# x0 transposed on VectorE in 32 by 32 squares instead of on TensorE

**Trace summary.** The page is one execution under the profiler, slowest core; times in us unless marked ns, Lnnn a source line. Parts: engine busy times, 40 slices in busy tenths (PEclk is TensorE's granted clock), DMA queues, the critical chain, the costliest instruction groups (busy, mean ns, idle before and its releaser), DMA issues.

```text
span 1302.2 us, 20785 instructions
## 1 busy us (share of the span) xinstructions
PE 1261.8 (97%) x5424; PEld 1010.1 (78%) x5424; DVE 1024.7 (79%) x2694; ACT 1053.6 (81%) x3555; POOL 984.2 (76%) x871
## 2 busy tenths in 40 slices
PE   0899999999999999999999999999999999999999
PEld 0677877778787777787787877777878777777777
DVE  3789888888728888898845888898882789888970
ACT  2688988889738999999846888898992889888891
POOL 7678888889718888888854888888882688888570
PEclk9999999999999999999999999999999999999999
DMA  5722222122211222222212122222220222222100
GB/s 163 206 70 70 70 69 59 46 50 64 68 46 24 70 70 70 71 70 70 62 15 65 47 50 51 69 69 71 70 70 6 66 70 71 69 57 54 33 1 1
DMA packets 135116, 81.18 MB, mean 62 GB/s; under 512 B 98325, under 2 KB 103509, under 8 KB 134742
## 3 DMA queue, kind: packets, MB, share of 16 engines
q1 hardware_dynamic: 124758, 77.22, 20.9%
q0 software_dynamic: 10240, 2.64, 2.5%
HBM read 73.24 MB, written 3.94 MB: 59 GB/s over the span
## 4 chain that ended last, share of the span: by engine, by line
PE 94%; POOL 2%; SPq 2%; DMA 1%; issue 1%; ACT 0%; DVE 0%; DVEq 0%
PE y_ps L429 22%; PE y_ps L430 22%; PE y_ps L433 22%; PE gram_ps L442 5%; PE y_ps L450 4%; PE x_ps L407 4%; PE x_ps L408 4%; PE x_ps L410 4%; POOL rows L349 2%; PE pair_ps L450 1%; PE y_ps L470 1%; PE x_ps L419 1%; SPq L280 1%; DMA blocks<-x0t 1%; PE y_ps L457 1%
## 5 line engine op out<-in xcount | busy, mean ns | idle before, releaser
L573 ACT ACTIVATE sums<-y_ps,x0t 128x128 f32<-128x128 f32 x3072 | 864.2, 400 | 61.5 <-PE y_ps L433 48.3
L367 POOL TENSOR_TENSOR sums<-sums 128x512 f32<-128x512 f32 x512 | 665.6, 1300 | 224.9 <-ACT sums L573 202.3
L678 DVE SCALAR_TENSOR_TENSOR sums<-y_ps,x0t,sums 128x128 f32<-128x128 f32 x2048 | 575.5, 344 | 135.0 <-PE y_ps L433 86.2
L429 PE MATMUL y_ps<-k_hi,x_hi 128*128 128x512 f32 x1280 | 544.5, 425 | 0.8 <-ACT x_hi L544 0.8
L430 PE MATMUL y_ps<-k_lo,x_hi 128*128 128x512 f32 x1280 | 507.6, 397 | 0.0
L433 PE MATMUL y_ps<-k_hi,x_lo 128*128 128x512 f32 x1280 | 507.1, 396 | 0.0
L349 POOL DMA_INDIRECT rows<-in_tables,idx x320 | 311.7, 974 | 58.6 <-issue 51.7
L429 PEld LDWEIGHTS y_ps<-k_hi,x_hi 128*128 128x128 f32 x1280 | 241.2, 188 | 64.3 <-ACT sums L573 1.3
L430 PEld LDWEIGHTS y_ps<-k_lo,x_hi 128*128 128x128 f32 x1280 | 242.0, 189 | 60.8
L433 PEld LDWEIGHTS y_ps<-k_hi,x_lo 128*128 128x128 f32 x1280 | 241.4, 189 | 59.0 <-DVE x_lo L663 0.4
L658 DVE TENSOR_TENSOR pair_lo<-pair_ps,pair_hi 120x512 fp32r<-120x512 f32 x217 | 148.1, 683 | 51.0 <-PE x_ps L410 49.9
(11 more groups left out here) (51 smaller groups left out, 439.9 us busy)
## 6 DMA issues: line engine op xcount, KB each, us to landing
pair_hi<-x_rows SPq DMA_DIRECT2D x224, 240.0 KB
xa<-x_rows SPq DMA_DIRECT2D x32, 240.0 KB
rows<-in_tables,idx POOLq DMA_INDIRECT x320
blocks<-x0t SPq DMA_DIRECT2D x256, 10.0 KB
x_rows<-rows SPq DMA_DIRECT2D x192, 20.0 KB, 1.7
gram<-in_k_t SPq DMA_DIRECT2D x1, 2560.0 KB, 11.7
k_sb<-in_k_t SPq DMA_DIRECT2D x1, 2560.0 KB
w_sb<-in_w_z SPq DMA_DIRECT2D x1, 768.0 KB
```

Source lines behind the costliest of these rows:

```text
L367: nc.gpsimd.tensor_tensor(total, total, more, ALU.add).then_inc(terms_added, 1)
L429: nc.tensor.matmul(ps[:, :], x1_hi[:, g % 2, n], k1_hi[:, k], start=True, stop=False)
L573: ins = nc.scalar.activation(term(j, place(s), r), y[:, o], ACT.Copy, scale=x0t[:, g % 2, j, m:m + 1])
L678: ins = nc.vector.scalar_tensor_tensor(term(j, 0, r), y[:, o], x0t[:, g % 2, j, m:m + 1], term(j, 0, r), ALU.mult, ALU.add)
```

**Starting point.**

- time, median of 3 runs (lowest, highest): 1306.45 us (1304.73, 1307.32)
- the profiled execution: its time, its span: 1303.95 us, 1302.2 us
- TensorE matmul busy: 1261.8 us (97%)
- VectorE, ScalarE, GpSimd busy: 1024.7 (79%), 1053.6 (81%), 984.2 us (76%)
- chain of work that ended last: TensorE 94% of the span
- TensorE's waits for `xa` from DMA, at transposes: 29.0 us in 2 times, the longest 26.6
- TensorE's wait for `blocks` from DMA, at the Gram product: 1.9 us, once
- all its other listed waits together: 7.5 us
- granted TensorE clock, mean: 0.999 of full speed
- 128 transposes, from 26.6 to 1204.5 us: median 265 ns each

**Computes.**

```python
e = jnp.stack([tbl_m[ids[:, m]] for m in range(40)], axis=1)      # 1024 x 40 x 16
x = x0 = e
for k in (k0, k1, k2):                                           # 128x40x40, 128x128x40, 128x128x40
    x = jnp.einsum('bhd,bmd,ohm->bod', x, x0, k)
    outputs.append(jnp.sum(x, axis=-1))
h = jnp.concatenate([jnp.concatenate(outputs, axis=1), dense_ctx], axis=1)
h = jnp.maximum(h @ W_top1 + b_top1, 0.0)
h = jnp.maximum(h @ W_top2 + b_top2, 0.0)
y = h @ W_top3                                                   # 1024 x 1
```

**Modification.**

`x0t` is made by one VectorE transpose a group, at slot 27, which works on squares of 32 by 32. Its source is a new tile `xq`, filled by eight more DMAs a group from the array in HBM, issued by SyncE behind the loads of `xa` and `pair_hi` and ahead of the filling of `blocks`. The four TensorE transposes a group, the ScalarE copy and the identity go. The last field dimension of `x0t` is padded from 40 to 64. The wait for the bank moves to the first matmul of the first layer.

```diff
-X0T_SLOT = 2
+X0T_SLOT = 27
-        ident = sb("ident", [PR, PR])
+        xq = sb("xq", [128, 2, NT, 32])
-        x0t = sb("x0t", [128, 2, NT, M])
+        x0t = sb("x0t", [128, 2, NT, 64])
...
+            def load_xq(g):
+                if g > 0:
+                    sp.wait_ge(x0t_ready, g)
+                at = slice(g * GB, (g + 1) * GB)
+                for half, (first, fields) in enumerate(((0, 32), (32, M - 32))):
+                    r = x0_rows[first:first + fields, at, :].rearrange("m b d -> m (b d)"
+                                                                       ).rearrange("m (j q i) -> q m j i", q=4, i=32)
+                    for q in range(4):
+                        sp.dma_start(xq[32 * q:32 * q + fields, half], r[q]).then_inc(xq_loaded, 16)
...
             load_x0(0)
+            load_xq(0)
             load_ids(2)
             store_rows(1)
             load_x0(1)
+            load_xq(1)
...
                     load_x0(g + 2)
+                    load_xq(g + 2)
                 if g + 1 < NG:
                     load_blocks(g + 1)
...
             def first_layer(g, c):
-                if c == 0:
-                    pe.wait_ge(x0t_ready, g + 1)
+                if c == 0 and g > 0:
+                    pe.wait_ge(z0_ready, g)
...
-            def transpose_x0(g):
-
-                if g > 0:
-                    pe.wait_ge(z0_ready, g)
-                pe.wait_ge(xa_loaded, (g + 1) * 16)
-                for j in range(NT):
-                    ins = nc.tensor.transpose(x1_ps[:, j * PR:(j + 1) * PR], xa[:, j * 128:(j + 1) * 128],
-                                              ident[:, :])
-                ins.then_inc(x0t_made, 1)
...
-                nc.scalar.activation(x0t[:, g % 2], transposed[:, :, :, 0], ACT.Copy).then_inc(x0t_ready, 1)
...
+            def transpose_x0(g):
+
+                dve.wait_ge(xq_loaded, (g + 1) * 8 * 16)
+                if g > 1:
+                    wait_taken(dve, ("y", g - 2, VEC[-1]))
+                    wait_taken(dve, ("y", g - 2, SCA[-1]))
+                    dve.wait_ge(blocks_loaded[g % 2], dmas(g - 2, TB))
+                nc.vector.transpose(x0t[:, g % 2].rearrange("n j (h i) -> n h j i", i=32), xq[:, :, :, :]
+                                    ).then_inc(x0t_ready, 1)
...
                     if g + 1 < NG and s in PAIR_SLOTS:
                         pair_products(g + 1, PAIR_SLOTS.index(s))
+                    if g + 1 < NG and s == X0T_SLOT:
+                        transpose_x0(g + 1)
...
             low_pair(0, NP - 1)
+            transpose_x0(0)
             low_x1(0)
             sum_x1(0)
```

More of the change, by code:

```diff
@@ L203, in cin_tower @@
         rows_stored = [sem(f"rows_stored{e}") for e in range(2)]
-        xa_loaded, zeroed = sem("xa_loaded"), sem("zeroed")
+        xa_loaded, xq_loaded, zeroed = sem("xa_loaded"), sem("xq_loaded"), sem("zeroed")
         rot_loaded = [sem(f"rot_loaded{c}") for c in range(NP)]
@@ L219, in cin_tower @@
         x1_hi_ready, x1_lo_ready, z0_ready = sem("x1_hi_ready"), sem("x1_lo_ready"), sem("z0_ready")
-        x0t_made = sem("x0t_made")
         x0t_ready = sem("x0t_ready")
@@ L279, in load_blocks @@
                     n = slice(b * D, (b + 1) * D)
-                    sp.dma_start(blocks[n, g % 2, :, b, 0:M], x0t[n, g % 2]).then_inc(blocks_loaded[g % 2], 16)
+                    sp.dma_start(blocks[n, g % 2, :, b, 0:M], x0t[n, g % 2, :, 0:M]).then_inc(blocks_loaded[g % 2], 16)
             def store_rows(g):
@@ L298, in _ @@
             sp.wait_ge(zeroed, 3)
-            for r in range(RC):
-                at = slice(r * M, (r + 1) * M)
-                sp.dma_start(ident[at, at], identity).then_inc(small_loaded, 16)
             store_rows(0)
             load_x0(0)
+            load_xq(0)
             load_ids(2)
@@ L383, in _ @@
                              ).then_inc(blocks_zeroed, 1)
-            pool.wait_ge(small_loaded, (1 + RC) * 16)
+            pool.wait_ge(small_loaded, 16)
             pool.wait_ge(blocks_zeroed, 1)
@@ L491, in group @@
                             gram_of_tile(g - 1, j + 2)
-                    if g + 1 < NG and s == X0T_SLOT:
-                        transpose_x0(g + 1)
                     if g + 1 < NG and s in P_SLOTS:
@@ L511, in group @@
                             make_out(q)
-            pe.wait_ge(small_loaded, (1 + RC) * 16)
-            transpose_x0(0)
             pe.wait_ge(w0_hi_ready, 1)
@@ L605, in group @@
                         keep_xa(g + 1)
-                    if g + 1 < NG and s == X0T_SLOT:
-                        keep_x0t(g + 1)
                     if g + 1 < NG and s in HI_SLOTS:
@@ L624, in _ @@
             keep_xa(0)
-            keep_x0t(0)
             for c in range(NP):
@@ L707, in group @@
                         sum_x1(g + 1)
-            nc.vector.memset(ident[:, :], 0.0).then_inc(zeroed, 1)
+            nc.vector.memset(xq[:, 1], 0.0).then_inc(zeroed, 1)
             nc.vector.memset(w1d_sb[:, :], 0.0).then_inc(zeroed, 1)
```

**After the run.** New time over old: 0.9879, so faster.

| | before | after |
|---|---|---|
| median, 4 runs each | 1305.59 us | 1289.62 us |
| lowest to highest | 1303.68 to 1307.32 | 1289.06 to 1290.94 |
| ratio, 95% interval | | 0.9879 (0.9862 to 0.9897) |
| the profiled execution, its span | 1303.95, 1302.2 us | 1289.06, 1287.3 us |

The change makes the kernel 16.0 us faster. The prediction was 1297.5 us with a range of 1291 to 1305.5: the right way, half of the gain, and the time lies outside the range.

The account below looks back on a forecast made before the run. The prediction took TensorE's own stream to bound the kernel. From 1306.45 us it took off 11.5 for the transposes and 0.4 for the early wait, and added 3 for the start: 1297.5 us, range 1291 to 1305.5.

Parts of the forecast that it names:

- TensorE sets the pace, so time comes back only where its stream gets shorter: Whole run: TensorE is 97% busy, the chain that ended last is 94% TensorE, and it waits for almost nothing after the start.
- The transposes cost 0.37 us a group, 11.5 us in all: TensorE, first transpose to the next slot's matmul, 45.07 to 45.44: 0.37 us saved in each of 31 groups, 11.5 us.
- VectorE's transpose takes 0.35 to 0.7 us and vanishes in a gap of 0.75 us: VectorE at slot 27: one added transpose of 256 elements a partition, 0.35 to 0.7 us, hidden in 0.75 us of idle.
- The rival: Square transpose takes 1.5 us; 0.75 us reaches TensorE in each of 31 groups, about 1320 us; slower had chance 0.10.
- 0.4 us come back at the first group's wait for `xa`: Start, ahead of group 1's transposes: the 2.33 us wait mostly turns into a wait for a bank, saving 0.4 us.
- The new loads delay the first `blocks` and cost 3 us: Start: group 1's eight new DMAs precede the first filling of `blocks`; up to 5 us, part hidden, taken as 3 us.
- the sum itself: Whole kernel: 1306.45 - 11.5 - 0.4 + 3 = 1297.5 us, with 0.80 for faster.

**Why the prediction was right in direction and half of the gain short.**

The gain is 16.0 us (1305.6 to 1289.6) and has two causes. **The main cause is the one forecast: four transposes a group are gone from the stream of TensorE, which sets the pace.** With these alone taken out (so that `x0t` doesn't hold x0), the kernel before took 1295.7 us against 1304.8, 0.71% less; put back into the changed kernel they cost 11.9 us. **The second was not in the forecast at all: the change moved the weights of the second layer in SBUF by 544 bytes, from an address 32 over a multiple of 64 bytes to a multiple of 128, and that is worth 4.7 to 6.1 us of the time behind the start.** (Byte 121056 is 96 over a multiple of 128.) The kernel before with its tiles at the new addresses and not one instruction changed took 1297.7 us against 1304.8, 0.47% less. The two effects add up to 1.18%, and the measured change is 1.21%.

The steady part, from the second Gram product of group 0 to the last of all, shows it without the scatter of the start. "An ordinary group" is the time from a group's second Gram product to that of the next, as a mean of 20 groups that hold no third layer and no engine that is late; within a trace they lie within 0.06 us of each other. The last column is the mean distance from one second-layer matmul to the next, over some 3,100 pairs of neighbours under 0.26 us apart.

| kernel | transposes on TensorE | the weights' address | steady part, us | an ordinary group, us | matmul to matmul, ns |
|---|---|---|---|---|---|
| before | yes | 32 over 64 | 1196.07 | 35.60 | 234.1 |
| before, only later tiles moved by 32 bytes | yes | 32 over 64 | 1195.52 | 35.58 | 234.1 |
| before, all tiles where the change has them | yes | multiple of 128 | 1191.38 | 35.43 | 232.7 |
| before, only the weights moved by 32 bytes | yes | multiple of 128 | 1189.99 | 35.38 | 232.1 |
| changed, with transposes on TensorE as well | yes | multiple of 128 | 1191.38 | 35.43 | 232.7 |
| before, transposes left out | no | 32 over 64 | 1186.12 | 35.18 | 234.2 |
| changed, at the old addresses | no | 32 over 64 | 1186.22 | 35.18 | 234.2 |
| changed | no | multiple of 128 | 1181.18 | 34.99 | 232.4 |

An ordinary group is 0.42 us shorter by the removal (35.60 to 35.18) and 0.19 us by the address on top (35.18 to 34.99), 0.61 in all.

Point by point:

- *TensorE sets the pace, so time comes back only where its stream gets shorter.* Right. It is busy 97% of the span before and after. Taking ScalarE's copy away and adding VectorE's transposes and the loads, with TensorE's work and all addresses equal, left the steady part at 1191.38 us, in one profile of each kernel.
- *The transposes cost 0.37 us a group, 11.5 us in all.* Nearly right, for reasons that cancel. From the matmul ahead of them to the second one behind, the removal saves 0.42 us, not 0.37, since the first matmul behind them held up the next as well. That makes 12.6 us in the 30 groups of the steady part, but only 10 arrived: with the transposes taken out alone, 2.4 us were given back in seven stretches, 2.0 of them in five. Three of the five are at the third layer, where TensorE, being earlier, waits longer for ScalarE's Gram copies (1.6 us in total before, 2.9 with the transposes out, 3.3 in the changed kernel). The other two, in groups 9 and 20, are where one of GpSimd's gathers starts 0.5 us later than usual, with the transposes and without: VectorE is late behind it, and TensorE's weight load then waits 0.49 us for a bank, where in the kernel before the same load shows no wait.
- *VectorE's transpose takes 0.35 to 0.7 us and vanishes in a gap of 0.75 us.* Right: 0.43 us, with 0.81 us of idle time left a slot later. The rival, a transpose of 1.5 us that reaches TensorE in every group, falls by the same row.
- *0.4 us come back at the first group's wait for `xa`.* Not seen. TensorE now runs three slots further and then waits 3.8 us for a bank in place of 2.3 for the load, and the matmuls behind the wait started at intervals of 0.42 to 0.47 us for longer (ten of them, against seven in the kernel before) ahead of their return to 0.23; the granted clock was 0.50, or 1.2 GHz, from 47.9 to 52.1 us, where in the kernel before it was 0.50 from 46.5 to 49.4.
- *The new loads delay the first `blocks` and cost 3 us.* Mis-sized for the two profiles that are compared here: both kernels start that Gram product at 68.0 us. SyncE began to issue the `blocks` DMAs 4.6 us later (56.14 for 51.50), but without the stalls that had stretched the issues before, and the wait for their landing again began at about 60.9 us and took 7.1. Whether the loads cost something here on average is open: the second Gram product came at 75.6 to 79.4 us in five profiles of kernels without them, and at 77.1, 80.7 and 80.9 in three with them. An estimate from the medians, each less the steady part of its profile, gives 106.4 to 109.6 us for everything else in the five kernels without the loads and 108.4 to 111.5 in the three with them, too much overlap to tell.
- *The step that failed* is the sum itself: it took for granted that what the diff doesn't name keeps its price, and so held no term for the pace of the matmuls. It left out 4.7 to 5.0 us of the steady part (1196.07 to 1191.38 with the transposes in place, 1186.22 to 1181.18 without them), and it charged 3 us for the start where the two profiles show none. That the removal brought 10 us and not the 11.9 that were counted for it and the wait for `xa` worked the other way. The rest of the 7.9 us between forecast and result is 0.9 by which the kernel before had been taken too slow (1306.45 for 1305.59) and 1.1 by which the medians differ more than the two profiles do.

How the pace was found: in the last group both kernels give TensorE the same 30 matmuls and one Gram product, and that took 7.57 us before and 7.52 after. It stayed at 7.57 with the transposes left out, went to 7.52 with the tiles moved, back to 7.58 with the changed kernel's tiles at the old addresses, and to 7.52 with the two weight tiles alone moved. 0.05 us in 30 matmuls is 1.6 ns each; in the 3,700 or so of the steady part that is 6 us.

Still open: why the whole set of moves gives 1.4 us less in the steady part (4.7) than the weights' alone (6.1). The difference is spread evenly, 0.06 us in an ordinary group, so it is no single wait. Open too are why GpSimd's gather is late in just groups 9 and 20, and what makes the two smaller stretches in groups 27 and 29 longer.

**What to carry to other kernels.**

Price a removal from a stream that sets the pace by the distance between its neighbours on both sides, with and without it, and then ask who will be late now that this engine is early: a delay of 0.5 us on GpSimd, which had cost nothing, reached TensorE once TensorE was faster. A change that adds, drops or resizes a tile moves every tile behind it: compare the addresses of the hot operands of the busiest engine before and after, put TensorE's weights on a multiple of 128 bytes, the one placement that was faster here, and before crediting a gain to the edit, time the old code at the new addresses. To find such an effect in two traces, lay landmarks that both programs share side by side, and look at a stretch where the instructions are the same.

**What the runs showed of the hardware that was not expected.**

A weight tile 32 bytes off costs matmuls of 512 columns time although their weight loads (188 to 189 ns) run under the matmul before (one every 233 ns) and TensorE waits for nothing: 7.57 us for 30 matmuls and a Gram product with `x1_hi` at byte 121056, and 7.52 with it at 121088. The time of one weight load in the records is the same in both, to a nanosecond, so the effect shows only in the distance from start to start. Only two remainders were tried, 96 and 0 over a multiple of 128; what a multiple of 64 that isn't one of 128 does is not shown, nor by what mechanism the address acts.

The Trainium skill, page "SBUF — State Buffer", section "Operand start alignment", says that an operand must start at a multiple of its element size, 4 bytes here, and adds that this is about legality and not speed and that its runs timed nothing. Both addresses keep that rule; for speed these runs show a difference. The Trainium skill, page "TensorE: Matmul & The Clock Gate", section "Wait — 56ns, not 53.3ns?", gives 215.7 ns from start to start of back-to-back matmuls of 512 columns at 2.4 GHz. Here it is 0.23 us with a granted clock of 1.00 in the stretches read, with weights of four bytes an element reloaded for each; the measurement decides for this kernel.

VectorE's transpose of 256 float32 elements a partition in squares of 32 took 427 to 439 ns in all 32 groups.
